# Attention scores of a key block: eight products of 64 rows by 32 columns in place of two of 64 by 128

## The edit

For each key block, the loop over the two heads now lies inside a loop over four groups of 32 keys. A product takes 32 columns of `Kt` as its weights and writes 32 rows of `S`; the queries that are streamed are the same for all four groups. The results, the buffers, the waits and the semaphore after the last product are unchanged.

```diff
-                    for hh in range(2):
-                        r = slice(64 * hh, 64 * hh + 64)
-                        mi = nc.tensor.matmul(
-                            out=S[k % 2][:, 512 * hh:512 * hh + n],
-                            lhsT=Kt[r, T * t + 128 * j:T * t + 128 * j + 128],
-                            rhs=QO[g % 2][r, SPW * t + q0:SPW * t + SPW], start=True, stop=True)
+                    for keys in range(0, 128, 32):
+                        o = T * t + 128 * j + keys
+                        for hh in range(2):
+                            r = slice(64 * hh, 64 * hh + 64)
+                            mi = nc.tensor.matmul(
+                                out=S[k % 2][keys:keys + 32, 512 * hh:512 * hh + n],
+                                lhsT=Kt[r, o:o + 32],
+                                rhs=QO[g % 2][r, SPW * t + q0:SPW * t + SPW], start=True, stop=True)
```

## The computation

```python
scores = jnp.einsum('bhqd,bhkd->bhqk', q, k) / sqrt(d_k) + mask
attn = softmax(scores)
out = jnp.einsum('bhqk,bhkd->bhqd', attn, v)          # then the output projection
x = layernorm(x + attention(x))
r = sigmoid(xr @ W_r.T); kk = square(relu(xk @ W_k.T))
x = layernorm(x + r * (kk @ W_v.T))                   # xr, xk: x mixed with the token before
```

## Baseline

| | before |
|---|---|
| median of 3 runs | 1306.85 us |
| span of the profiled execution, slowest core | 1305.2 us |
| spans of the 8 cores in it | 1298.2 to 1305.2 us |
| TensorE busy with products | 1202.2 us (92%) |
| of it score products (line 917), all widths | 187.5 us, 1280 products |
| TensorE idle ahead of score products | 39.0 us, of which 37.8 us ended by the exponential |
| ScalarE busy | 743.9 us (57%) |
| VectorE busy | 847.7 us (65%) |
| mean granted TensorE clock of that core | 0.961 |

### Its profile

How to read it: one execution, slowest core, us unless ns; L and a number is a source line. 1 busy time by engine, 2 the same in 40 slices (tenths; PEclk the granted TensorE clock), 3 DMA queues, 4 the chain that set the end, 5 groups by cost and what they waited for, 6 DMA issues and landing times.

```text
span 1305.2 us, 44125 instructions; the slowest of 8 cores (1298.2 to 1305.2 us)
## 1 busy us (share of the span) xinstructions
PE 1202.2 (92%) x17636; PEld 575.2 (44%) x17636; DVE 847.7 (65%) x1232; ACT 743.9 (57%) x1019; POOL 375.0 (29%) x477
## 2 busy tenths in 40 slices
PE   5999998889979999999998999799998899879996
PEld 1445443334433444445664455344443344334453
DVE  0015477868766777862656476457877687678896
ACT  1246666667666776764334554567766677467231
POOL 4001215321153011551216311432113502143152
PEclk9999998899988999999999999899998899889998
DMA  9985854753622337235673447252371234642203
GB/s 141 191 253 137 202 112 133 167 178 101 224 76 75 115 120 236 71 107 163 202 233 123 143 157 237 72 168 77 131 222 52 91 113 147 203 162 79 109 26 130
DMA packets 55352, 185.17 MB, mean 142 GB/s; under 512 B 11888, under 2 KB 28144, under 8 KB 39920
## 3 DMA queue, kind: packets, MB, share of 16 engines
q0 software_dynamic: 19152, 117.45, 31.4%
q1 hardware_dynamic: 36000, 64.89, 15.6%
HBM read 157.39 MB, written 31.46 MB: 145 GB/s over the span
## 4 chain that ended last, share of the span: by engine, by line
PE 67%; DMA 9%; ACT 5%; issue 5%; SPq 5%; DVE 4%; POOL 3%; ACTq 0%; DVEq 0%; POOLq 0%
PE DB L842 45%; PE S L917 8%; PE PVb L967 8%; SPq L1355 5%; DMA rb<-rec 5%; ACT P L1047 5%; PE S L842 3%; DMA kact<-xt 2%; DMA x<-x 1%; DMA y<-x 1%; PE DB L951 1%; DVE rec L1109 1%; PE DB L901 1%; DVE x L1171 1%; POOL QO L1303 1%
## 5 line engine op out<-in xcount | busy, mean ns | idle before, releaser
L1047 ACT ACTIVATE P<-S 128x1024 bf16<-128x1024 f32 (+3 forms) x640 | 538.5, 894 | 178.3 <-PE S L917 175.7
L842 PE MATMUL DB<-xT,ring 128*32 128x512 bf16 (+1 forms) x3200 | 216.4, 382 | 14.3 <-DMA xT<-xt 11.3
L917 PE MATMUL S<-QO,Kt 64*128 64x512 bf16 (+3 forms) x1280 | 187.5, 360 | 39.0 <-ACT P L1047 37.8
L967 PE MATMUL PVb<-P,Vt 128*32 128x512 bf16 (+3 forms) x2560 | 184.8, 366 | 11.4 <-DVE u_s L1215 9.4
L1303 POOL TENSOR_TENSOR QO<-u_s,rb 128x512 bf16<-128x512 f32 x63 | 84.0, 1333 | 376.1 <-DMA rb<-rec 344.2
L842 PEld LDWEIGHTS DB<-xT,ring 128*32 128x32 bf16 (+1 forms) x3200 | 109.8, 97 | 96.1 <-issue 24.5
L1239 POOL DMA_DIRECT2D ring<-wscr x88 | 51.4, 584 | 319.5 <-PE DB L842 233.6
L917 PEld LDWEIGHTS S<-QO,Kt 64*128 64x128 bf16 x1280 | 49.3, 94 | 187.9 <-issue 186.9
L1128 DVE TENSOR_TENSOR psum<-psum,P 128x1024 bf16<-128x1024 bf16 x144 | 117.7, 818 | 15.0
L1126 DVE TENSOR_TENSOR psum<-psum,P 128x1024 bf16<-128x1024 bf16 x144 | 105.0, 729 | 32.7 <-ACT P L1047 32.1
L842 PE MATMUL DB<-ring,QO 128*32 128x512 bf16 (+1 forms) x1808 | 112.7, 384 | 7.5 <-DVE x L1147 5.3
(11 more groups left out here) (133 smaller groups left out, 1347.0 us busy)
## 6 DMA issues: line engine op xcount, KB each, us to landing
ring<-wscr POOLq DMA_DIRECT2D x88, 1024.0 KB, 6.3
rb<-rec SPq DMA_DIRECT2D x504, 32.0 KB, 3.1
x<-x SPq DMA_DIRECT2D x28, 512.0 KB, 9.4
y<-x SPq DMA_DIRECT2D x28, 512.0 KB, 6.8
wscr<-ring SPq DMA_DIRECT2D x12, 1024.0 KB, 6.1
xT<-xt POOLq DMA_DIRECT2D x6, 1024.0 KB, 12.3
ring<-wq POOLq DMA_DIRECT2D x8, 256.0 KB, 22.0
ring<-wk POOLq DMA_DIRECT2D x8, 256.0 KB, 22.6
```

The costliest lines, as they stand in the source:

```text
L842: mi = nc.tensor.matmul(out=out[r:r + w], lhsT=lhs[:, r:r + w], rhs=rhs, start=(cch == 0), stop=(cch == NCH - 1))
L917: mi = nc.tensor.matmul(out=S[k % 2][:, 512 * hh:512 * hh + n], lhsT=Kt[r, T * t + 128 * j:T * t + 128 * j + 128], rhs=QO[g % 2][r, SPW * ...
L967: mi = nc.tensor.matmul(out=PVb[r:r + 32, q0:SPW], lhsT=Vt[:, D * j + 128 * t + r:D * j + 128 * t + r + 32], rhs=P[:, o:o + n], start=j == ...
L1047: nc.scalar.activation(out=P[:, p0:p0 + 1024].rearrange("p (h w) -> p h w", w=512)[:, :, 0:n], in_=S[k % 2][:].rearrange("p (h w) -> p h w ...
```

## A guess before measuring

TensorE was taken to bound the kernel. With the break around score bursts unchanged, only the added instructions counted, 5 us in narrow blocks, for a forecast of 1312 us, range 1262 to 1336 us.

## Measured

The edit cost 2.1% of the run time.

With eight products per key block the kernel takes 1337.8 us (median of 4 runs, 1334.01 to 1340.06); the kernel before took 1307.49 us in the runs beside it. The ratio is 1.0213, with a 95% interval of 1.0187 to 1.0239: about 28 us slower. All eight cores show it (spans of 1318.7 to 1337.3 us), at granted clocks of 0.963 to 0.970, like those of before (0.961 to 0.971).

What follows compares the result with a forecast made beforehand.

Steps and rivals of the forecast that it cites:

- the break around a score burst: Weight loader's idle 0.16 to 0.42 us before score loads and value-product loads; expected to stay, as row count still changes.
- The rival: Around score bursts: break follows column count alone, now 32 everywhere; most of 60 us goes, near 1260 us; faster: chance 0.31.
- a burst would grow by some 5 us in all: Score bursts: narrow blocks at 27 ns a pair would add 21 us together; a quarter, 5 us, was taken.
- narrow blocks being held to 27 ns: Narrow score blocks: eight load-product pairs need 0.22 us in place of 0.16, 0.11 and 0.055; full-width blocks hold their pace.
- Then only the added instructions count: Score products: with the break staying, only 3,840 more products and as many weight loads cost time, put at 5 us.

## Review

### Why the direction was right and the size was not

**The main cause, which the prediction did not have.** The change adds 3,840 products and as many loads to TensorE's program, which comes by DMA in packets of 256 instructions. TensorE works off 256 instructions in about 7.5 us before (median over all packets and cores) and in 6.3 us after, and at 35 places in place of 9 on the slowest core it stood still with nothing on record that it waited for, 30.8 us in all in place of 4.2. Of the 23 stops of over 0.4 us, 20 end at one and the same place of a block of 256, which is taken for a packet's first instruction. In the mean of all eight cores this idle time rose from 5.2 to 27.4 us; these 22 us and the 6.4 us by which the score bursts (the score products of one unit of attention, 320 in all) grew make up the measured 28. With the old two score products and 3,840 products added elsewhere, by halving dense ones at no cost in the array, the kernel took 1321.9 us beside 1305.3, 17 us more. With three quarters of the narrow dense products and loads taken out of either kernel, eight score products in place of two made 6.8 us. Together these are some 23 us of the measured 28, and the rest is within the interval of the halving run alone (5 us either way).

The Trainium skill describes this in "Runtime: NRT & Kernel Launch", section "Instruction fetch mechanics": instructions are refilled in blocks of 256 by a DMA queue of their own. The trace agrees, with 44,835 instructions in 175 packets. The same section of the Trainium skill calls the cost of crossing a block mostly hidden; here it is not, with 26.2 us of stops at one place of the block on the slowest core.

**Why the packets come late: other transfers, for the most part.** With repeated weight loads cut to an eighth (older weights used for the rest) the changed kernel fell from 1.0213 to 0.9996 of the kernel before, a gain of 28 us, where the kernel with two products gained 13 us by the same cut. So some 15 us hang on other traffic. The changed kernel's trace agrees: for 18 of those 20 stops the core's 16 DMA engines were busy with other transfers 70% of the time or more between the first instruction of the block before and the start of the late packet. Ahead of the stop that ended at 642.11 us their busy share was 1.00 (634.16 to 639.62 us).

Two of the 20 are exceptions, with shares of 0.27 and 0.02; in the second, ahead of the stop that ended at 648.96 us, the packet started 4.1 us after the block before (642.11 to 646.20 us) with the DMA engines almost idle. What held these two is not shown, and what in the traffic holds the others was not tried.

**That the break around a score burst would stay: right.** The weight loader still stands idle 0.42 us ahead of the score loads (median, as before) and up to some 0.4 us ahead of the value loads. The rival, that the break follows the column count alone and 60 us go, is out: equal columns did not help while the row count changes from 128 to 64. The Trainium skill, "TensorEngine Tiling (Array Packing)", section "Tiling Modes", says that a change of tiling mode, as opposed to a change of tile, drains TensorE; the breaks of 0.42 us in this trace agree.

**That a burst would grow by some 5 us in all: right in size, wrong in its reason.** It was put down to narrow blocks being held to 27 ns for a load and its product. That price was read from eight products of 256 columns in 0.22 us; but these went to four tiles, two to each, so that a tile streamed 512 columns, which take 0.22 us by the forecast's own figure. The row shows streaming and no price of an instruction. In fact a burst of 256 + 128 columns grew by 20 ns, as did one of 512 + 512: six more products in a block start 3.3 ns apart, and no width changes that. For 320 bursts that is 6.4 us, and 6.8 us was measured with three quarters of the dense instructions taken out.

**The step that failed** is the sentence "Then only the added instructions count", in the way it was then priced: by the pace of products and loads in the array alone. That an instruction must also be brought in had no term. This missing term measured 17 us with the added instructions alone, and 22 us of idle time in the changed kernel, where the forecast for the whole change was 5 us. The trace of before held the warning: 145 packets of 16 KB, and stops of 4.2 us ended by no wait on record, 3 of the 5 longest at one place of a block of 256. That the kernel came out slower, as the forecast held likeliest, is thus partly luck: of the 28 us only 6 came from the products themselves. Nor does the range say more: the median of 1337.8 us lies just above its end at 1336 us, and 1.0213 times the 1306.85 us that the forecast started from, 1334.7 us, just inside it.

### What to carry to other kernels

When a change adds instructions to the engine that sets the time, look at the instruction queue and at idle time ended by "issue": packets times 256 gave the program here, and the time in which the engine works off 256 of them (6.3 us here) is, as far as these traces show, about what a fetch has, among all other transfers. A row of equal products that breaks off with no wait, again and again at the same place of 256, is the sign of it. Then fewer, larger instructions may gain: with dense products as one of 128 by 128 the kernel with eight score products gained some 16 us, while the one with two, which hardly stopped, lost 5 us. And a finer cut that costs the array nothing can still cost the program: halved dense products cost 17 us.

### What the runs showed of the hardware that had not been expected

- A wait that is long fulfilled isn't free between products: with three behind each group of four products the loader stood idle 0.21 us between groups, but for the first few of a run, and a group took 0.34 us in place of 0.22; with 7,680 such waits the kernel took 204 us longer.
- A packet of 256 instructions took about 1.0 us to transfer (median) in the kernels with two and with eight score products, with all weight loads or few. If packets and blocks of 256 are counted off in order, no packet's first instruction ran sooner than 2.2 us after the packet had started.
- Products on eight tiles of 64 by 32 start 3.3 ns apart, and a product of 512 columns cut into halves cost nothing visible: 12 added pairs in a run of 30 took 0.02 us.
- Dense products as one of 128 by 128 in place of four of 128 by 32, about half the program in all (19,299 instructions for 37,155), left the kernel with two score products 0.36% slower. Its stops ended by issue were only 4.2 us before on the slowest core, so there was little to win.
